# Two queues for the first key and query stacks, and the first group's maxima split ahead of the turn

## Chip, cores and metric

One Trainium2 chip, all eight cores, each with two of the sixteen images. The metric is the device time of the slowest core in microseconds (us), the median of several executions. One execution was also taken with the hardware profiler; durations in this text come from it.

## What is computed

The reference runs two blocks one behind the other on `x` of 16x128x32x32 (1024 positions per image):

```python
qkv = xs @ W_proj + b_proj                       # 8 heads of 16
w = softmax(einsum('bshd,bthd->bsth', q, k) * SCALE)
out = einsum('bsth,bthd->bshd', w, v) @ W_out + b_out + xs

qkv = conv1x1(x)                                 # 384 channels
agg = grouped_conv1x1(depthwise_conv5x5(qkv))
q, k = relu(q), relu(k)                          # heads of 8, of qkv and of agg
out = (v k^T) q / (sum of k . q + EPS)
x + conv1x1(out)
```

The first is softmax attention over 1024 keys, the second linear attention with a 5x5 depthwise convolution.

## The kernel before

**Order.** The order of nearly all work is written out by hand in `SCHEDULE` (line 177): a list of steps, in a front part, 64 slots and a part "behind all attention". Every engine walks the same list (`make_plan`, line 336) and does its share of each step, in that order; semaphores hold an engine until its inputs are there. So where a step stands fixes what is ahead of it on each engine, and an engine that waits holds all its later steps. SyncE issues DMAs in the same order, so it too holds what stands behind a wait.

**Attention.** For precision, queries and keys are each split into three bf16 parts. TensorE projects (`k.0.0`, `q.0.0`, ...: lines 945 to 948), ScalarE copies the result twice (lines 1210 and 1213), GpSimd makes the second and third part in three operations (lines 894 to 901). Twelve `load_stack` steps copy the parts, within SBUF, into stacks of 96 rows (lines 760 to 783): `load_stack.b.quad.k` for the keys of four heads (a quad), `load_stack.b.quad.i` for half `i` of their queries. Each is six transfers: three of the first part, two of the second, one of the third, with a wait ahead of each part. All are issued by SyncE.

The softmax's row maxima come from products of their own (`mx`, 256 in all): TensorE multiplies 128 queries by 512 keys, VectorE takes the maximum (line 1462). There are eleven groups of queries; the first two are 256 wide and belong to the first quad, so they need the same two stacks, the third belongs to the second quad. Only the first group's 16 products don't use the stacks: they work on wide fp32 copies (`kf`, `qf`; line 1146). When a group's maxima are complete (`mx_col`, line 1466), they become three more rows of the query stack, so that the scores come out with the maximum taken off: the step `mxT` turns them by transposes on TensorE (line 982), VectorE negates and splits them into three bf16 rows in four operations (lines 1361 to 1368), and the step `mx_rows` issues one transfer for each of the three (SyncE, line 852). Only then may the group's first `scores` run (wait at line 1163).

A slot has two `scores` (four products each, two PSUM banks each), ScalarE's exponentials of them (line 1278), and usually one `weigh` (eight or sixteen products with the values, line 1193). In between, `osum`, `o_wide`, `den`, `wout` divide and project a finished group.

**Second block.** `qkv`, `rnm` and others follow as soon as attention's output is there. The convolution's taps are shared out by hand: `conv` steps on TensorE, `dve` taps on VectorE (line 1491), and `pool` taps, a product by ScalarE (line 1332) and an addition by GpSimd (line 930).

**The start.** `warm` is a product with no use (line 1130); it keeps TensorE at work. `fills.0` is a transfer on ScalarE's queue that writes ones under the key stack (line 1285). In the front `mxT.0.0` stands directly behind the first group's 16 products and `v.0.0`, ahead of every product of the second group; `mx_rows.0` stands behind five of that group's products; `load_stack.0.1.k` and `load_stack.0.1.0` (second quad) follow in slots 0 and 1. The first product of the third group is the 33rd `mx` in the list, at the end of slot 1. Its wait is for the second quad's two stacks (lines 1151 and 1152). Products behind the 16th use three PSUM banks until the first `weigh`.

## Time and profile before

| | us |
|---|---|
| Median of 3 executions (339.23 to 340.85) | 340.46 |
| The profiled execution, own time | 340.55 |
| Its span, first to last instruction, slowest core | 338.8 |
| Spans of the eight cores | 336.2 to 338.8 |
| TensorE busy | 323.0 (95%) |
| VectorE busy | 289.1 (85%) |
| ScalarE busy | 239.6 (71%) |
| GpSimd busy | 160.4 (47%) |

Times in the profile count from the start of the span. PE is TensorE (PEld its weight loads), DVE VectorE, ACT ScalarE, POOL GpSimd, SPq and ACTq the queues of SyncE and ScalarE that issue DMAs; L1154 is line 1154 of the kernel, and `out<-in` names the tensors that an instruction writes and reads. A releaser behind `<-` is what ended an engine's idle time. The granted clock of TensorE is 1.00 in nearly the whole span, the higher of its two levels.

### The profile page before, as it was taken

Reading aid. Unit: us, or ns where it says so; the run is one execution under the profiler, and the core shown is the slowest. Engines: PE = TensorE matmul, PEld = TensorE weight load, DVE = VectorE, ACT = ScalarE, POOL = GpSimd, SP = SyncE. Lnnn points to the kernel's source line nnn. Section 1 sums busy time; section 2 is a strip of 40 time slices with the busy share of each in tenths; the row PEclk is TensorE's granted clock in tenths of the full one; section 3 lists DMA queues with packets and bytes.
Section 4 is the critical chain, followed back from the end, with each engine's and each line's share of the span. In section 5 each row is a group of like instructions: output and inputs, shape, how many; then the busy total and the mean of one; then the engine's idle time right before and its main releaser. Section 6 shows DMA issues by size and latency. Waiting matters only on the chain.

```text
span 338.8 us, 6677 instructions; the slowest of 8 cores (336.2 to 338.8 us)
## 1 busy us (share of the span) xinstructions
PE 323.0 (95%) x2381; PEld 154.8 (46%) x2381; DVE 289.1 (85%) x516; ACT 239.6 (71%) x369; POOL 160.4 (47%) x146
## 2 busy tenths in 40 slices
PE   7878899999999999999999999998999999999996
PEld 2233534432333333333355443453556566667583
DVE  2678899999987989998898979899986789999954
ACT  1443756475867589997997989696998866657651
POOL 3633347600005013654768396956117658847810
PEclk9999999999999999999999999999999999999999
DMA  5477438000016610010330033000640032000001
GB/s 141 90 100 104 57 60 117 21 0 0 5 8 117 72 49 3 1 49 0 88 72 1 4 78 80 0 3 1 153 96 4 3 87 54 2 0 3 33 32 62
DMA packets 16615, 15.66 MB, mean 46 GB/s; under 512 B 6590, under 2 KB 13126, under 8 KB 16582
## 3 DMA queue, kind: packets, MB, share of 16 engines
q1 hardware_dynamic: 15960, 15.14, 22.6%
q8 instruction: 19, 0.31, 0.5%
q10 hardware_dynamic: 622, 0.10, 0.3%
q14 instruction: 14, 0.11, 0.1%
HBM read 1.76 MB, written 1.05 MB: 8 GB/s over the span
## 4 chain that ended last, share of the span: by engine, by line
PE 61%; DVE 25%; issue 4%; DMA 3%; SPq 3%; POOL 3%; ACT 1%; ACTq 0%; DVEq 0%; POOLq 0%
PE o_ps L1193 15%; PE st L1177 12%; DVE mx_half L1462 11%; PE mxs L1154 10%; DVE dw L1491 7%; PE misc L1041 6%; PE misc L1009 3%; POOL dw L930 3%; DMA bq<-in_L_conv_b_proj 2%; PE misc L1154 1%; PE misc L1003 1%; DMA q_stack<-dw 1%; SPq L782 1%; SPq L779 1%; PE mxs L1146 1%
## 5 line engine op out<-in xcount | busy, mean ns | idle before, releaser
L930 POOL TENSOR_TENSOR dw<-dw,dw_product 128x448 f32<-128x448 f32 (+3 forms) x102 | 121.4, 1203 | 95.7 <-ACT dw_product L1332 82.7
L1462 DVE TENSOR_REDUCE mx_half<-mxs 128x1 f32<-128x512 f32 x216 | 140.1, 680 | 20.2 <-PE mxs L1154 12.6
L1278 ACT ACTIVATE probs<-st 128x1024 f32<-128x1024 f32 x86 | 85.7, 1025 | 28.4 <-PE st L1177 27.3
L1154 PE MATMUL mxs<-k_stack,q_stack 96*128 96x512 bf16 x209 | 75.4, 383 | 5.1 <-DVE mx_half L1462 2.2
L1491 DVE SCALAR_TENSOR_TENSOR dw<-padded,w_dw_sb,dw 128x448 f32<-128x448 f32 (+3 forms) x98 | 76.2, 810 | 3.2 <-POOL dw L930 2.8
L1177 PE MATMUL st<-q_stack,k_stack 99*128 99x256 bf16 (+1 forms) x352 | 73.7, 321 | 0.3 <-ACT probs L1278 0.3
L1332 ACT ACTIVATE dw_product<-padded,w_dw_sb 128x448 f32<-128x448 f32 (+3 forms) x102 | 64.5, 662 | 5.1 <-POOL dw L930 4.8
L1154 PEld LDWEIGHTS mxs<-k_stack,q_stack 96*128 96x128 bf16 x209 | 19.4, 97 | 63.0 <-DVE mx_half L1462 44.2
L1193 PE MATMUL o_ps<-probs,v_sb 128*32 128x256 f32 (+1 forms) x480 | 45.8, 479 | 0.0
L1177 PEld LDWEIGHTS st<-q_stack,k_stack 99*128 99x128 bf16 x352 | 33.0, 98 | 25.7 <-issue 6.8
L1278 ACT ACTIVATE l_raw<-st 128x1024 f32<-128x1024 f32 x21 | 21.5, 1024 | 7.0 <-PE st L1177 6.2
L894 POOL TENSOR_TENSOR dw_product<-dw_product,dw 128x512 f32<-128x512 f32 x8 | 9.2, 1155 | 28.5 <-ACT dw_product L1213 28.5
L1041 PE MATMUL misc<-k_stack,conv_w 128*32 128x288 f32 (+2 forms) x360 | 22.2, 390 | 0.4 <-ACT q_raw L1225 0.3
L1278 ACT ACTIVATE q_agg<-st 128x1024 f32<-128x1024 f32 x21 | 21.6, 1026 | 0.8 <-PE st L1177 0.7
L918 POOL TENSOR_TENSOR conv_w<-own_channel,w_stack 128x1920 f32<-128x1920 f32 x1 | 3.4, 3422 | 37.4 <-DMA w_stack<-w_dw_sb 37.4
L1193 PEld LDWEIGHTS o_ps<-probs,v_sb 128*32 128x32 f32 x480 | 11.7, 108 | 16.9 <-issue 11.2
L1462 DVE TENSOR_REDUCE mx_half<-misc 128x1 f32<-128x512 f32 x27 | 18.4, 682 | 0.9 <-PE misc L1154 0.7
L1193 PE MATMUL o_ps<-l_raw,v_sb 128*32 128x256 f32 (+1 forms) x112 | 19.2, 496 | 0.0
L1193 PE MATMUL o_ps<-q_agg,v_sb 128*32 128x256 f32 (+1 forms) x112 | 19.0, 492 | 0.0
L1041 PEld LDWEIGHTS misc<-k_stack,conv_w 128*32 128x32 f32 x360 | 11.0, 108 | 10.8 <-issue 2.5
L1009 PE MATMUL misc<-x_all,w_qkv_t 128*128 128x512 f32 (+1 forms) x24 | 11.6, 562 | 0.4 <-DVE x_all L1405 0.4
L1154 PE MATMUL misc<-k_stack,q_stack 96*128 96x512 bf16 x27 | 10.3, 381 | 0.0
(241 smaller groups left out, 388.6 us busy)
## 6 DMA issues: line engine op xcount, KB each, us to landing
k_stack<-dw SPq DMA_DIRECT2D x24, 128.0 KB, 4.7
q_stack<-dw SPq DMA_DIRECT2D x48, 64.0 KB, 3.3
...
q_stack<-mx_part SPq DMA_DIRECT2D x18, 2.0 KB
```

What stands on the lines that cost most here:

```text
L894: pool.tensor_tensor(left, left, parts[b][:, PARTS * t, half(i)], ALU.subtract).then_inc(rest_ready, 1)
L918: pool.tensor_tensor(conv_w[:, :, :], own_channel[:, :].unsqueeze(1).broadcast_to(shape), w.unsqueeze(2).broadcast_to(shape), ALU.mult).th ...
L930: pool.tensor_tensor(acc, acc, dw_product[:, adds % PRODUCTS, 0:n], ALU.add).then_inc(pool_adds, 1)
L1009: return pe.matmul(to[:, 0:CHUNKS[b][n][1]], w_qkv_t[:, t, :], y[:, chunk(b, n)], start=True, stop=True)
L1041: ins = pe.matmul(grid(to[32 * j:32 * j + 32, 0:rows * SIDE]), conv_w[:, (j * CT + t) * TAPS + dx, :], image[:, r * rows:r * rows + rows, ...
L1154: pe.matmul(banks[COUNT.bank[step]], q_stack[0:STACK, hf, h, queried], k_stack[0:STACK, b, h, half(kh)], start=True, stop=True).then_inc(m ...
L1177: ins = pe.matmul(to, k_stack[0:STACK + PARTS, b, quad * QUAD + h, tile(kt)], q_stack[:, hf, quad * QUAD + h, at], start=True, stop=True)
L1193: ins = pe.matmul(o_ps[32 * h:32 * h + 32, 0:width(g)], v_sb[:, b, kt, c0:c0 + 32], moving, start=(kt == 0), stop=(kt == KT - 1))
L1278: act.activation(probs_of(s, i), st[:, heads, :], ACT.Exp, scale=SCALE).then_inc(probs_ready, 1)
L1332: act.activation(grid(to), taps_of(b, c, t, tap), ACT.Copy, scale=w_dw_sb[:, t, tap:tap + 1]).then_inc(product_ready, 1)
L1462: dve.tensor_reduce(mx_half[:, g % 2, at, kh:kh + 1], banks[COUNT.bank[step]], AX.X, ALU.max).then_inc(mx_taken, 1)
L1491: ins = dve.scalar_tensor_tensor(out=acc, in0=taps_of(b, c, t, tap), scalar=w, in1=acc, op0=ALU.mult, op1=ALU.add)
```

## The change

- The six transfers of the first quad's first queries, `load_stack.0.0.0`, are issued by ScalarE instead of SyncE (`BY_SCALAR`); `load_stack` becomes a function of the issuing engine.
- For the first group alone, VectorE negates and splits the maxima as columns (128x8) right behind `mx_col`, with four operations; TensorE turns the three parts together, as bf16 products with a bf16 identity `unit_b` (two products of 12 rows); VectorE copies 12x256 to `first_rows` in one operation; SyncE issues one transfer in place of three. `unit_b` is one copy at VectorE's start.
- `SCHEDULE` is written anew. In the front, two warm-ups and then three products, with the SyncE step `load_x.1` among them, stand between `kf.0.1` and `q.0.0` in place of five products. `mxT.0.0` stands behind three products of the second group and `v.0.0`; `mx_rows.0` behind the first two `scores`. The third group's first product is still the 33rd, now behind the first `scores` of slot 2. There are 15 `warm` in place of 14, 104 `dve` taps in place of 101, 103 `pool` in place of 106; all other steps are the same in number.

```diff
@@ -144,6 +144,11 @@
     return QUAD * width(g) // 128
+def row_transfers(g):
+    return sum(PARTS if x else 1 for x in range(g % 2, g + 1, 2))
 def turned_rows(g):
...
@@ -176,157 +181,156 @@
 SCHEDULE = """
 # Front.
-warm*8 load_x.0 warm kf.0.0 qf.0.0 k.0.0 mx*3 k.0.1 mx*3 load_bias kf.0.1 mx*3 fills.0 load_x.1 mx*2 q.0.0 mx*2
-load_stack.0.0.k mx warm mx*2 v.0.0 load_stack.0.0.0 mxT.0.0 v.0.1 q.0.1 warm mx warm mx*2 warm mx*2 mx_rows.0 warm
-mx*2
+warm*2 load_x.0 warm*6 load_bias kf.0.0 qf.0.0 k.0.0 mx*3 k.0.1 mx*3 kf.0.1 warm*2 mx*2 load_x.1 mx q.0.0 warm mx*3
+load_stack.0.0.0 load_stack.0.0.k mx*3 fills.0 warm mx q.0.1 v.0.1 mx*3 v.0.0 mxT.0.0 warm mx*3 warm mx*3
 # Slot 0.
-scores mx*2 load_stack.0.1.k w_qkv.0.0 mx*2 scores
+scores*2 mx_rows.0 mx w_qkv.0.0 load_stack.0.1.k
 # Slot 1.
-scores mx k.1.0 mx weigh mx load_stack.0.1.0 w_proj.0.0 mx scores mx v.1.0 mx*2
+scores k.1.0 mx*2 weigh mx load_stack.0.1.0 w_proj.0.0 scores mx warm mx v.1.0 mx
 # Slot 2.
-scores mx mxT.0.1 scores mx
+scores mx scores mxT.0.1 mx*2 weigh
 # Slot 3.
-scores mx load_rest weigh scores mx*2 mx_rows.1 mx pw_full weigh mx k.1.1 mx*3 q.1.0 mx*2
+scores load_rest mx scores mx_rows.1 mx weigh pw_full mx k.1.1 mx*4 q.1.0 mx*2 o_copy.0
...
 # Slot 50.
-scores*2 mx den.1.1 weigh pool.0.1.1 dve.0.0.0 dve.0.0.1 pool.0.0.1 mx
+scores*2 den.1.1 dve.0.1.1 mx weigh
 # Slot 51.
-scores pool.0.0.2 mx wout.1.0 scores dve.0.1.0 mx*2 qkv.1.0 dve.0.1.0 pool.0.0.2 weigh dve.0.1.0 pool.0.0.1 mx qkv.1.3
-mx dve.0.0.2
+scores pool.0.0.1 dve.0.0.0 pool.0.0.2 mx pool.0.0.1 wout.1.0 dve.0.1.0 mx dve.0.1.0 scores qkv.1.0 mx weigh dve.0.1.0
+pool.0.0.2 mx pool.0.0.1 qkv.1.3 mx
 # Slot 52.
-scores qkv.1.6 scores dve.0.1.0 dve.0.0.2
+scores dve.1.0.0 dve.0.0.2 mx_rows.8 qkv.1.6 mx*2 pool.0.1.0 scores weigh dve.0.0.1 dve.1.0.0 mx o_copy.7
 # Slot 53.
-scores mx*2 o_copy.7 weigh scores mx weigh pool.1.0.0 mx dve.0.0.1*2
+scores dve.0.0.2 scores weigh
...
 """
@@ -475,6 +479,7 @@
+BY_SCALAR = [(0, 0, 0)]
 LOADS = [step[1:] for step in PLAN if step[0] == "load_stack"]
...
@@ -567,6 +572,10 @@
         mx_col = sb("mx_col", [128, 2, QB])
...
         mx_rest = sb("mx_rest", [QB, 2, ROW])
+        first_parts = sb("first_parts", [128, PARTS * QB], BF16)
+        first_rest = sb("first_rest", [128, QB])
+        first_rows = sb("first_rows", [PARTS * QUAD, ROW], BF16)
+        unit_b = sb("unit_b", [128, 128], BF16)
         probs = sb("probs", [128, 2, QUAD, HALF])
...
@@ -646,6 +655,9 @@
         mx_full, mx_col_ready = sem("mx_full"), sem("mx_col_ready")
...
             sem("mx_part0_ready"), sem("mx_part1_ready"), sem("mx_parts_ready"))
...
         mx_rows_loaded = [sem(f"mx_rows_loaded{i}") for i in range(2)]
...
@@ -753,36 +765,35 @@
             return pairs(s, 0) + pairs(s, 1)
+        def load_stack(eng, b, quad, what):
...
+                if n == 0:
+                    eng.wait_ge(part0_ready, split + 1)
+                elif n == order.count(0):
+                    eng.wait_ge(part1_ready, split + 1)
+                elif n == order.count(0) + order.count(1):
+                    eng.wait_ge(parts_ready[SPLITS[split]], 1)
+                if what == "k":
+                    eng.dma_start(k_stack[to, b, heads, :], parts[b][rows, PARTS + part, :]).then_inc(
+                        stack_loaded[b, quad, what], 16)
...
         block = ctx.enter_context(nc.Block())
...
         def _(sp):
...
             sp.dma_start(w_in_sb[:, :], w_in).then_inc(front_loaded, 16)
...
@@ -795,8 +806,8 @@
                         sp.dma_start(b_out_sb[:, :], b_out.rearrange("(c a) -> c a", a=1)).then_inc(mid_loaded, 16)
...
                         sp.dma_start(w_proj_load, w_proj).then_inc(mid_loaded, 16)
-                elif kind == "load_stack":
-                    load_stack(*step[1:])
+                elif kind == "load_stack" and step[1:] not in BY_SCALAR:
+                    load_stack(sp, *step[1:])
                 elif kind == "load_bias":
...
@@ -847,7 +858,12 @@
                     g = step[1]
                     quad, hf, at = group(g)[1], *queries(g)
-                    sp.wait_ge(mx_parts_ready, g + 1)
+                    if g == 0:
+                        wait_unit_free(sp, "mxT", 0, 0)
+                        sp.dma_start(q_stack[STACK:STACK + PARTS, hf, quad * QUAD:quad * QUAD + QUAD, at],
+                                     first_rows[:, :]).then_inc(mx_rows_loaded[0], 16)
+                        continue
+                    sp.wait_ge(mx_parts_ready, g)
                     for i in range(PARTS):
...
@@ -975,7 +991,15 @@
                 if name == "mxT":
...
                     if g == 0:
-                        pe.wait_ge(consts_ready, 1)
+                        pe.wait_ge(unit_b_ready, 1)
+                        pe.wait_ge(first_parts_ready, 1)
+                        rows = PARTS * QUAD
+                        for n in range(FIRST // 128):
+                            ins = pe.matmul(to[0:rows, tile(n)], first_parts[:, n * rows:n * rows + rows], unit_b[:, :],
+                                            start=True, stop=True)
+                        return ins
+                    pe.wait_ge(consts_ready, 1)
                     pe.wait_ge(mx_col_ready, g + 1)
...
@@ -1160,7 +1184,7 @@
                     b, quad = group(g)[0:2]
...
                     if j == 0 and i == 0:
-                        pe.wait_ge(mx_rows_loaded[g % 2], (g // 2 + 1) * PARTS * 16)
+                        pe.wait_ge(mx_rows_loaded[g % 2], 16 * row_transfers(g))
                     if s == 0:
...
@@ -1277,6 +1301,8 @@
                     act.wait_ge(st_full, len(SETS) * s + i + 1)
...
                         probs_ready, 1)
+                elif kind == "load_stack" and step[1:] in BY_SCALAR:
+                    load_stack(act, *step[1:])
                 elif kind == "fills":
...
@@ -1357,14 +1383,17 @@
                     p, n, m = g % 2, turned_rows(g), turned_columns(g)
                     turned = src[0:n, 0:m]
-                    need(dve, mx_rows_loaded[p], g // 2 * PARTS * 16)
+                    if g == 0:
+                        dve.tensor_copy(first_rows[:, :], src[0:PARTS * QUAD, 0:FIRST]).then_inc(dve_freed, 1)
+                        return
+                    need(dve, mx_rows_loaded[p], 16 * row_transfers(g - 2))
                     dve.tensor_scalar(mx_part[0:n, p, 0, 0:m], turned, -1.0, None, ALU.mult).then_inc(mx_part0_ready, 1)
-                    dve.wait_ge(mx_part0_ready, g + 1)
+                    dve.wait_ge(mx_part0_ready, g)
                     dve.scalar_tensor_tensor(out=mx_rest[0:n, p, 0:m], in0=turned, scalar=-1.0, in1=mx_part[0:n, p, 0, 0:m],
...
                     dve.tensor_copy(mx_part[0:n, p, 1, 0:m], mx_rest[0:n, p, 0:m]).then_inc(mx_part1_ready, 1)
-                    dve.wait_ge(mx_part1_ready, g + 1)
+                    dve.wait_ge(mx_part1_ready, g)
                     dve.tensor_tensor(mx_part[0:n, p, 2, 0:m], mx_rest[0:n, p, 0:m], mx_part[0:n, p, 1, 0:m],
...
@@ -1438,6 +1467,8 @@
             sums = v_sb[:, :, :, 0:dims].rearrange("p b k (h d) -> p (b k) h d", d=DH + 1)[:, :, :, DH:DH + 1]
...
             dve.memset(v_sb[:, :, :, dims:VW], 1.0).then_inc(values_ready, 1)
+            dve.wait_ge(const_step, IDENT_STEPS)
+            dve.tensor_copy(unit_b[:, :], ident[:, :]).then_inc(unit_b_ready, 1)
             dve.wait_ge(front_loaded, 16 * WEIGHT_DMAS["front"])
...
@@ -1465,6 +1496,20 @@
                         dve.wait_ge(mx_taken, n + 1)
...
                             mx_col_ready, 1)
+                    if n + 1 == mx_to(1):
+                        n, by_tile = blocks(0), "p (t h) -> p t h"
+                        column, left = [x.rearrange(by_tile, h=QUAD) for x in (mx_col[:, 0, 0:n], first_rest[:, 0:n])]
+                        part = [first_parts[:, 0:PARTS * n].rearrange("p (t i h) -> p t i h", i=PARTS, h=QUAD)[:, :, i, :]
+                                for i in range(PARTS)]
+                        dve.wait_ge(mx_col_ready, 1)
+                        dve.tensor_scalar(part[0], column, -1.0, None, ALU.mult).then_inc(first_part0_ready, 1)
+                        dve.wait_ge(first_part0_ready, 1)
+                        dve.scalar_tensor_tensor(out=left, in0=column, scalar=-1.0, in1=part[0], op0=ALU.mult,
+                                                 op1=ALU.subtract).then_inc(first_rest_ready, 1)
+                        dve.wait_ge(first_rest_ready, 1)
+                        dve.tensor_copy(part[1], left).then_inc(first_part1_ready, 1)
+                        dve.wait_ge(first_part1_ready, 1)
+                        dve.tensor_tensor(part[2], left, part[1], ALU.subtract).then_inc(first_parts_ready, 1)
                 elif kind == "pw_full":
...
```

## Rows read from the trace of the kernel before

**Rows 1.** Busy us by stretch: PE, PEld, DVE, ACT, POOL; clock, DMA share, GB/s.

```profile
40.00:75.00 35.00, 33.36 (x247) 15.22 (x246) 33.20 (x64) 20.93 (x31) 15.36 (x11) 1.00 0.31 51
75.00:225.00 150.00, 149.45 (x959) 58.25 (x958) 133.45 (x237) 123.56 (x165) 67.30 (x53) 1.00 0.18 36
225.00:280.00 55.00, 51.96 (x574) 29.60 (x574) 47.19 (x73) 45.37 (x68) 27.75 (x21) 1.00 0.24 54
280.00:323.00 43.00, 42.63 (x386) 27.95 (x385) 42.33 (x75) 28.56 (x66) 31.31 (x31) 1.00 0.06 17
```

**Rows 2.** Chain that ended last, from 21 to 38 us: start, us, what.

```profile
21.91 0.18 DVE mx_col L1466
...
25.70 0.57 SPq L852
...
26.32 0.63 SPq L779
...
34.25 3.88 DMA q_stack<-dw
```

**Rows 3.** Timeline of SyncE's queue: start, us, instruction, count.

```profile
2.28 1.31 SPq L802 DMA_DIRECT2D bq<-in_L_conv_b_proj  x2
...
18.45 4.35 SPq L782 DMA_DIRECT2D q_stack<-dw  x6
24.29 1.99 SPq L852 DMA_DIRECT2D q_stack<-mx_part  x3
```

**Rows 4.** Timeline of ScalarE and its queue.

```profile
2.61 1.27 ACTq L1264 DMA_DIRECT2D bq<-in_L_conv_b_proj  x2
...
14.52 0.69 ACT L1217 ACTIVATE probs<-st,bq 128x512 f32<-128x512 f32 x1 [0.85 <-PE st L943]
14.53 0.85 ACTq L1285 DMA_DIRECT2D k_stack<-two_ones  x1
17.74 0.69 ACT L1210 ACTIVATE dw<-st,bq 128x512 bf16<-128x512 f32 x1 [2.54 <-PE st L948]
```

**Rows 5.** Timeline of GpSimd, the last operation of the split of `q.0.0`.

```profile
21.03 1.15 POOL L899 TENSOR_TENSOR dw<-dw_product,dw 128x512 bf16<-128x512 f32 x1
```

**Rows 6.** Timeline of TensorE.

```profile
13.36 1.12 PE L943 MATMUL st<-x_all,conv_w 128*128 128x512 f32 x2
...
14.95 0.59 PE L1146 MATMUL mxs<-probs 16*128 16x512 f32 x1
...
16.58 1.13 PE L948 MATMUL st<-x_all,conv_w 128*128 128x512 f32 x2
...
25.88 0.39 PE L1154 MATMUL mxs<-k_stack,q_stack 96*128 96x512 bf16 x1 [1.31 <-DMA q_stack<-dw]
26.11 0.38 PE L1130 MATMUL o_ps<-ident 128*128 128x512 bf16 x1
...
29.16 0.60 PE L1177 MATMUL st<-q_stack,k_stack 99*128 99x256 bf16 x4
...
38.17 0.60 PE L1154 MATMUL mxs<-k_stack,q_stack 96*128 96x512 bf16 x2 [0.64 <-DMA q_stack<-dw]
```

**Rows 7.** Timeline of VectorE.

```profile
22.64 0.41 DVE L1361 TENSOR_SCALAR mx_part<-st 4x256 bf16<-4x256 f32 x1 [0.56 <-PE st L982]
...
26.31 0.69 DVE L1462 TENSOR_REDUCE mx_half<-mxs 128x1 f32<-128x512 f32 x1 [2.05 <-PE mxs L1154]
...
27.52 1.28 DVE L1462 TENSOR_REDUCE mx_half<-mxs 128x1 f32<-128x512 f32 x2
```

**Rows 8.** Two views: landings of `q_stack` (10 to 60 us); TensorE's waits (45 to 75 us).

```profile
DMA to landing us min/median/max: 2.6/3.9/5.5
...
PE mxs L1154 <- DVE mx_half L1462: 1.2, 4, 0.4
```

**Rows 9.** Costliest groups of the page: count, busy us, mean ns of one, idle before.

```profile
L1491 DVE SCALAR_TENSOR_TENSOR dw<-padded,w_dw_sb,dw 128x448 f32<-128x448 f32 (+3 forms) x98 | 76.2, 810 | 3.2 <-POOL dw L930 2.8
```

**Rows 10.** Busy us by stretch, columns as in rows 1.

```profile
22.50:23.00 0.50, 0.50 (x7) 0.50 (x6) 0.36 (x1) 0.00 (x0) 0.00 (x0) 1.00 0.37 76
```

187 lines of the change are left out of this document (90 added, 97 removed).

## Prediction, on record before the change was run

> **What bounds the kernel now.** I first cut the span into stretches by busy time. From 75 to 225 us TensorE is busy 149.45 of 150 us; from 225 to 280 it lacks 3.04 us; from 280 to 323 VectorE is the full engine with 42.33 of 43 us [rows 1]. An engine that is full cannot make up for a late start, so whatever the change does to the first 40 us comes through to the end almost whole. Then I followed the chain of waits through that start. Two joints matter: the first group's rows of maxima, which go from VectorE to SyncE's queue at 24.29, and the first maximum product of the third group at 38.17, for which TensorE waits on the last transfer of the second quad's query stack [rows 2, 3, 6]. That transfer is late because SyncE's queue issues one thing after another: the first quad's queries, the rows of maxima (24.29 to 26.28), then twelve transfers for the second quad, the last issued at 34.25 [rows 2, 3].
>
> **Part 1: the first queries' stack on ScalarE's queue.** SyncE starts these six transfers at 18.45, when the first split of the queries is barely written (ScalarE's copy ends at 18.43), so there is no queue to overtake. They end at 22.80 because the last part is only finished by GpSimd at 21.03 + 1.15 = 22.18 [rows 3, 4, 5]. TensorE reads the stack at 25.88, 3.7 us after that last issue began [rows 6]. So moving the issue saves nothing by itself; only an earlier GpSimd split would. The new order gives a little of that. Before, five maximum products fill TensorE from the end of `kf.0.1` (14.48) to `q.0.0` at 16.58. After, two warm-ups stand there, 0.22 us each (bf16 products of that size start 0.23 apart at 25.88 and 26.11 [rows 6]), then two products and a third that needs the wide keys' second half (ScalarE's copy ends at 14.52 + 0.69 = 15.21 [rows 4]). Products of different heads run side by side, in two passes: the first set before took 1.06 us, from 14.48 to 14.95 + 0.59 [rows 6]. The third starts at 15.21 and ends near 16.3. `q.0.0` starts 0.3 us earlier, and so do its copies, GpSimd's split (21.9) and the last issue.
>
> What ScalarE's queue charges for one issue is not shown for this transfer. The like pair is the small bias load: 1.27 us for two on ScalarE, 1.31 for two on SyncE, so 0.64 and 0.66 each; the dearest is 0.85 for the fills [rows 3, 4]. I take 0.64, as the bias pair is the same transfer on both queues. With it the five earlier issues are out before GpSimd is done, and the stack lands at 25.86 − 0.3 = 25.55. With 0.85 the three first issues end at 21.3, the next two at 23.0, and the stack lands about 1.1 us later. The queue holds ScalarE until about 22.5; the fills, `q.0.1` and both `v` copies behind it are done by about 28, and nothing needs them before the first scores. The Trainium skill's "DMA: Bandwidth & Descriptors", section "Issuing engines are not separate DMA queues", says that issuing from several engines saves only the sequencer's issue time, since the transfers interleave on the same DMA engines. It speaks against this part, and by that rule too the sum stays as it is.
>
> **Part 2: the first group's maxima.** Four VectorE operations behind the turn, the first of 0.41 us [rows 7], become four on 128x8 columns ahead of it; the nearest row is the 0.18 us of the column reduction of like size [rows 2]. I take 0.2 each; they fit in VectorE's wait for the stack (2.05 us before the reduction at 26.31 [rows 7]), so they cost nothing, and if that cover were gone they would cost 0.8. One copy behind the turn replaces them, 12x256 from PSUM, taken as 0.41 like the 4x256 operation [rows 7] (0.18 at the least, as the column reduction; 0.8 if it were as slow as two such operations). The three issues (1.99 us [rows 3]) become one of 0.66. The one-time copy of the identity lies in VectorE's wait for the weights.
>
> By itself that would bring the rows forward by more than 2 us. But in the new order the turn `mxT.0.0` stands behind three products of the second group and `v.0.0`, where before it stood ahead of every product of that group. TensorE works in order, so the turn now waits for the stack: products at 25.55, VectorE's first reduction 0.43 later at 25.98 (25.88 to 26.31 before), three reductions to 27.84 (26.31 to the middle of the pair 27.52 + 1.28 [rows 7]); `v.0.0` and the turn end before that. The copy runs to 28.27, the issue from 28.3 to 28.96. Before, SyncE was through with the rows at 26.28.
>
> **Part 3: who waits behind it.** On SyncE's queue the second quad's keys and queries stand behind the rows. They start at 29.0 instead of 26.32: **2.7 us later** [rows 2]. Their twelve transfers need 11.85 us from the first issue to TensorE's product at 38.17 [rows 2, 6]; that comes at 40.9. Is TensorE there by then? The first scores start when the rows have landed. No row has that time. The first scores at 29.16 did not wait, so it is at most 3.5 us from the last issue at 25.70 [rows 2, 6]; the fastest listed landing in that tensor is 2.6 [rows 8], and a quicker one only lets TensorE wait longer. So scores start between 30.9 and 31.8. From them to the third group's first product it took 9.0 us, of which 0.64 were the wait itself [rows 6], so TensorE arrives at 39.3 to 40.2, and waits. The late first scores are hidden behind the later stack.
>
> At 40.9 one set of scores more is done than at the same joint before (0.60 us [rows 6]), so TensorE is 2.1 us late. From 40 to 75 us TensorE idles 1.64 us and VectorE 1.80 [rows 1]. VectorE is late by the whole 2.7, so at least 0.9 stays; at most all of 2.1. Since 1.2 of TensorE's idle time there are waits for VectorE's maxima [rows 8], which a later VectorE doesn't shorten, I take **2.0 us**.
>
> **Part 4: the re-laid rest.** The slots behind slot 3 hold the same products, scores and weighings. VectorE gets 104 convolution taps instead of 101, GpSimd 103 instead of 106. Three taps at VectorE's mean of 0.81 us [rows 9] are 2.4 us, against 16.5 us of idle VectorE from 75 to 225 alone [rows 1]: no cost while that cover holds, 2.4 without it. Behind all attention there are 51 VectorE taps in both and 34 instead of 33 for GpSimd: no cost, as GpSimd is busy 31.31 of 43 us there [rows 1], and one addition of 31.31/31, 1.0 us, at most. The extra warm-up in slot 1 (0.22) lies inside the wait of part 3.
>
> **Sum.** The profiled execution took 340.55 us, span 338.8 and 1.75 around it; it stands 0.09 above the median of 340.46. 340.55 + 2.0 = 342.55, so I say 342.5, 0.6% above the median. A measurement of this kernel can tell about 0.5% (1.7 us) from no change. The forecast is slower; its own range is 341.4 (only 0.9 stays) to 343.0.
>
> **Rivals.**
>
> *Own ring (no change).* On a queue of its own the last query transfer might not share ordering with the keys still in SyncE's queue, and land in the 2.6 us of the fastest listed one [rows 8] instead of 3.7. Then stack, turn and SyncE's queue are 1.1 us earlier, TensorE is 1.0 late instead of 2.1, and the time is 341.5. For it: on SyncE's queue the queries stand right behind six key transfers of double size. Against: the DMA engines' share is down to 0.37 at 22.5 to 23.0 [rows 10], right behind that last issue, and it still took 3.7 us; the second quad's last took 3.88 [rows 2]. The Trainium skill's "DMA: Bandwidth & Descriptors", section "Queues, rings and completion order", has each DMA engine alternate between its rings by packets; by that rule this rival gains. Chance 0.27.
>
> *Slots 51 to 63 close up (faster).* TensorE's 3.04 us of idle time between 225 and 280 [rows 1] hang on where VectorE's taps stand among `wout.1.0`, `qkv.1.0` and `den`. The new order moves them. It must win back more than 2.0 us to be not slower, 3.7 to be faster by 0.5%, or 2.7 beside the own ring. All of it gives 340.55 + 2.0 − 3.0 = 339.5; with the own ring 338.5. For it: VectorE has 7.8 us of room there. Against: slots 50 to 53 hold ten taps in both orders. Chance 0.22, of which 0.15 for more than 0.5%.
>
> *Dear issue (slower still).* 0.85 us for each issue on ScalarE, stack 1.1 us later, all behind it too: 343.6. For it: the fills' 0.85. Against: the bias pair. Chance 0.13.
>
> **Numbers.** The forecast has 0.38, of which 0.06 fall inside 0.5%. Faster: 0.15. Same: 0.27 + 0.07 + 0.06 = 0.40. Slower: 0.32 + 0.13 = 0.45. The range leaves a tenth at either end: from 338.7, where the close-up joins the own ring, to 344.2, the dear issue with 0.6 for a cover that fails.
>
> **What would show it.** Right: SyncE's single row transfer issued near 28.3, its next stack near 29.0, TensorE idle about 1 to 2 us before the third group's first product near 40.9, and an unchanged gap between stretches behind 75. Wrong: the first group's turn before 26 us, a query stack landed before 24.6, the third group's first product at or before 38.2, or TensorE idle well under 3 us from slot 51 to the end of attention.

## The result, and the profile after

The changed kernel took 347.89 us (median of 4 executions, 346.36 to 351.6), the kernel before on the same chip 339.85 (339.20 to 340.85, 4 executions): a ratio of 1.0219, 95% interval 1.0149 to 1.0288. The prediction was 342.5 with a range up to 344.2. The direction was right, the size was not.

First the spans of the cores (profiled execution of 351.6 us). One core decides the time, and it is not like the others. The other three executions look the same: their slowest cores (344.6 to 347.5 us) are those with the lowest mean clock (0.974 to 0.980).

```profile
core: us from the first to the last instruction, mean granted TensorE clock
...
core 1: 349.9 us, clock 0.970
core 2: 340.7 us, clock 1.000
...
core 4: 340.4 us, clock 1.000
```

Two things have to be told apart: what the new order costs on a core whose TensorE keeps its upper clock (cores 2 and 4), and what falls of the clock add (all others). For both I use one measure, the **lag**: the start of a slot's first exponential, counted from the core's first maximum product, less the same in the kernel before (there every core agrees within 0.4 us with the one I use, core 4). A positive lag is time lost. From slot 19 on the two orders put different work between the same exponentials, so a single slot's lag there tells where the work stands as well as what was lost; the end does not have this. In us:

| changed kernel | slot 0 | slot 3 | slot 6 | slot 12 | slot 18 | slot 47 | slot 55 | end |
|---|---|---|---|---|---|---|---|---|
| core 4, no fall | 0.8 | 2.3 | 3.1 | 3.3 | 3.2 | 4.7 | 1.7 | 3.5 |
| core 2, no fall | 0.8 | 2.5 | 3.4 | 3.6 | 3.5 | 5.1 | 2.0 | 3.6 |
| core 1, three falls | 2.7 | 3.7 | 9.7 | 10.0 | 9.8 | 14.7 | 11.7 | 13.9 |

**A core without a fall.** SyncE's queue on core 4 (start, us, instruction, count; its first maximum product is at 8.1, that of the core in the rows of before at 10.0, so a time of those rows is 1.9 less on this scale):

```profile
25.89 0.83 SPq L863 DMA_DIRECT2D q_stack<-first_rows  x1
26.76 3.94 SPq L787 DMA_DIRECT2D k_stack<-dw  x6
30.74 3.79 SPq L790 DMA_DIRECT2D q_stack<-dw  x6
...
39.06 3.66 SPq L855 DMA_DIRECT2D w_out_pad<-in_L_conv_W_out  x8
```

The rows go out once, at 25.89 (17.8 behind the first maximum product; 14.3 before [rows 3]), and the second quad's stacks follow at 26.76 instead of 26.32 − 1.9 = 24.4 [rows 2]: 2.3 us later. ScalarE and its queue on core 4:

```profile
16.34 4.36 ACTq L790 DMA_DIRECT2D q_stack<-dw  x6
20.73 0.82 ACTq L1311 DMA_DIRECT2D k_stack<-two_ones  x1
```

The six issues with the waits between them take 4.36 us where SyncE took 4.35 [rows 3]; each by itself takes 0.55 to 0.64 us, on SyncE 0.56 to 0.60. TensorE on core 4:

```profile
14.46 1.12 PE L964 MATMUL st<-x_all,conv_w 128*128 128x512 f32 x2
...
23.23 0.39 PE L1178 MATMUL mxs<-k_stack,q_stack 96*128 96x512 bf16 x1 [1.09 <-DMA q_stack<-dw]
...
38.55 0.39 PE L1178 MATMUL mxs<-k_stack,q_stack 96*128 96x512 bf16 x1 [0.90 <-DMA q_stack<-dw]
...
45.91 0.39 PE L1178 MATMUL mxs<-k_stack,q_stack 96*128 96x512 bf16 x1 [0.98 <-DVE mx_half L1493]
```

The first stack is there 15.1 us behind the first maximum product (15.9 before [rows 6]), the third group's first product 30.4 behind it (28.2 before): **2.2 us late at the joint**, where the prediction has 2.7 (40.9 instead of 38.17). One set of scores more is done by then (0.60), so the loss is 1.6 where the prediction has 2.1. At 45.91 TensorE waits for VectorE's maxima, and VectorE on the same core shows that it is short of work earlier and waits for a load later:

```profile
22.01 0.17 DVE L1512 TENSOR_TENSOR first_parts<-first_rest,first_parts 128x8 bf16<-128x8 f32 x1
...
25.45 0.40 DVE L1387 CAST first_rows<-misc 12x256 bf16<-12x256 f32 x1
...
32.07 0.69 DVE L1493 TENSOR_REDUCE mx_half<-o_ps 128x1 f32<-128x512 f32 x1 [1.44 <-PE o_ps L1178]
...
34.34 0.69 DVE L1493 TENSOR_REDUCE mx_half<-mxs 128x1 f32<-128x512 f32 x1 [0.98 <-PE mxs L1178]
...
44.56 0.69 DVE L1519 TENSOR_TENSOR l_agg<-same_head,w_pw_load 128x128 f32<-128x128 f32 x3 [0.91 <-DMA w_out_pad<-in_L_conv_W_out]
```

In slots 0 and 1 VectorE now stands 1.44 and 0.98 us without a maximum to take. In the same stretch of before (core 4 too) its one wait is 0.47 us:

```profile
34.01 0.69 DVE L1462 TENSOR_REDUCE mx_half<-mxs 128x1 f32<-128x512 f32 x1 [0.47 <-PE mxs L1154]
```

**The falls.** Core 1 by stretches of 3 us (columns as in [rows 1]; the first product is at 7.2):

```profile
13.20:16.20 3.00, 3.00 (x14) 1.08 (x13) 2.13 (x4) 1.27 (x2) 1.75 (x3) 1.00 0.68 119
16.20:19.20 3.00, 2.98 (x7) 0.84 (x5) 3.00 (x6) 0.00 (x0) 2.75 (x3) 0.84 1.00 115
19.20:22.20 3.00, 3.00 (x6) 1.09 (x5) 1.96 (x7) 0.01 (x1) 0.00 (x0) 0.50 0.33 65
22.20:25.20 3.00, 3.00 (x13) 2.30 (x13) 0.87 (x2) 2.03 (x6) 1.58 (x2) 0.53 0.08 15
...
25.50:46.00 20.50, 17.58 (x129) 8.97 (x128) 15.02 (x30) 11.40 (x20) 4.06 (x4) 1.00 0.52 69
46.00:53.00 7.00, 3.42 (x6) 1.16 (x7) 5.05 (x8) 0.55 (x1) 3.04 (x3) 0.71 0.81 115
```

The granted clock goes to 0.50, the lower of its two levels (1.2 GHz), from 11.0 us behind the first product on, for 6.8 us; again at 41.7 and at 181.6 us. Ahead of the first fall, which starts at 18.2, TensorE is busy (all but 0.02 us from 16.20 on), but with 16-row maximum products and one warm-up alone. Ahead of the second, which starts at 48.9, it has waited since 45.5 for VectorE's maxima:

```profile
49.40 1.21 PE L1178 MATMUL mxs<-k_stack,q_stack 96*128 96x512 bf16 x2 [3.94 <-DVE mx_half L1493]
```

What core 1 loses against core 4 is 1.4 us at slot 3, 5.2 more at slot 6 and 3.4 more at slot 47, together 10.0 of the 10.4 us between 13.9 and 3.5 at the end. Of the 5.2, 3.0 lie in that wait (3.94 us against 0.98 on core 4), nearly all of it ahead of the fall: the last load that VectorE's `pw_full` step needs landed 3.6 us behind its issue on core 1, 2.2 on core 4. So the falls cost some 7.0 us and the late load 3.0. In this execution six cores fall at 11 to 12.3 us, four at 39 to 42, two at 176 to 182; before, one core did (at 12.2 us, for a lag of 0.2 at the end). A fall comes on some cores and not on others that run the same instructions.

On two of the four chips used below one core in eight falls for 20 to 27 us soon behind the first maximum product in most executions, and the kernel before has cores of that length and mean clock there too (6 to 13 us longer), so experiments are read from cores: the lag, the **steady cores** (mean span of those with a mean clock of 0.995 or more) and the **middle core** (median span of all cores of all executions; executions above 365 us are left out). One fall of 3.4 us leaves a mean clock of 0.995, so a steady core can have had one. The two measures are 340.4 and 341.6 for the changed kernel, 337.2 and 337.1 for the profiled execution of before, and the middle core of the kernel before is at 336.9 to 337.2 on the other chips.

### The profile page after: what moved, and what is told of

It reads as the page before. It is cut to its first block, busy times and chain, and to the rows that moved or that the text cites. A ratio compares the mean times of both kernels' runs of the same rounds, so it can differ in the third digit from the quotient of the medians.

```text
span 349.9 us, 6681 instructions; the slowest of 8 cores (340.0 to 349.9 us)
## 1 busy us (share of the span) xinstructions
PE 332.9 (95%) x2382; PEld 158.9 (45%) x2382; DVE 289.8 (83%) x521; ACT 236.3 (68%) x366; POOL 158.6 (45%) x146
## 4 chain that ended last, share of the span: by engine, by line
PE 77%; DVE 9%; SPq 7%; DMA 2%; issue 2%; ACT 2%; POOL 1%; POOLq 0%; ACTq 0%
PE o_ps L1217 14%; PE st L1201 13%; PE mxs L1178 12%; PE misc L1065 7%; DVE mx_half L1493 5%; PE misc L1033 3%; SPq L842 3%; PE misc L1178 2%; PE misc L964 2%; PE st L1170 1%; PE misc L1027 1%; PE misc L1048 1%; SPq L787 1%; DMA k_stack<-padded 1%; PE misc L1154 1%
## 5 line engine op out<-in xcount | busy, mean ns | idle before, releaser
L946 POOL TENSOR_TENSOR dw<-dw,dw_product 128x448 f32<-128x448 f32 (+3 forms) x102 | 119.5, 1185 | 101.1 <-ACT dw_product L1358 89.9
L1493 DVE TENSOR_REDUCE mx_half<-mxs 128x1 f32<-128x512 f32 x216 | 140.3, 680 | 20.9 <-PE mxs L1178 14.3
L1178 PE MATMUL mxs<-k_stack,q_stack 96*128 96x512 bf16 x209 | 76.5, 394 | 7.4 <-DVE mx_half L1493 6.5
L1358 ACT ACTIVATE dw_product<-padded,w_dw_sb 128x448 f32<-128x448 f32 (+3 forms) x102 | 63.4, 655 | 6.4 <-POOL dw L946 6.1
L1065 PE MATMUL misc<-k_stack,conv_w 128*32 128x288 f32 (+3 forms) x400 | 26.9, 416 | 0.0
L1217 PEld LDWEIGHTS o_ps<-probs,v_sb 128*32 128x32 f32 x480 | 11.9, 110 | 15.9 <-issue 10.4
L1065 PEld LDWEIGHTS misc<-k_stack,conv_w 128*32 128x32 f32 x400 | 13.1, 115 | 12.3 <-issue 3.2
L1319 ACT COPY o_sb<-o_ps 128x256 f32<-128x256 f32 (+1 forms) x11 | 5.2, 469 | 15.5 <-PE o_ps L1217 15.4
L1234 ACT ACTIVATE dw<-misc,bq 128x512 bf16<-128x512 f32 x6 | 4.1, 691 | 15.1 <-PE misc L964 15.1
```

The source lines that it names most:

```text
L946: pool.tensor_tensor(acc, acc, dw_product[:, adds % PRODUCTS, 0:n], ALU.add).then_inc(pool_adds, 1)
L1065: ins = pe.matmul(grid(to[32 * j:32 * j + 32, 0:rows * SIDE]), conv_w[:, (j * CT + t) * TAPS + dx, :], image[:, r * rows:r * rows + rows, ...
L1178: pe.matmul(banks[COUNT.bank[step]], q_stack[0:STACK, hf, h, queried], k_stack[0:STACK, b, h, half(kh)], start=True, stop=True).then_inc(m ...
L1217: ins = pe.matmul(o_ps[32 * h:32 * h + 32, 0:width(g)], v_sb[:, b, kt, c0:c0 + 32], moving, start=(kt == 0), stop=(kt == KT - 1))
L1358: act.activation(grid(to), taps_of(b, c, t, tap), ACT.Copy, scale=w_dw_sb[:, t, tap:tap + 1]).then_inc(product_ready, 1)
L1493: dve.tensor_reduce(mx_half[:, g % 2, at, kh:kh + 1], banks[COUNT.bank[step]], AX.X, ALU.max).then_inc(mx_taken, 1)
```

## Experiments

**The parts alone.** First the split ahead of the turn with one row transfer, in the order of before and on SyncE's queue; then the queue alone in the kernel before; then the undo of the queue.

```diff
 # split alone: the changed kernel, and
-BY_SCALAR = [(0, 0, 0)]
+BY_SCALAR = []
 # and the whole order of before
```

> The kernel before with its own schedule and SyncE's queue for all stacks; only the first group's maxima are split ahead of the turn and go in one transfer. Theory 'order': with the turn ahead of the second group this part alone brings SyncE's next stacks forward by 1.5 to 1.8 us, the 0.64 us wait for the third group's first product goes, and the time is 0.3 to 0.8 us below the kernel before: 339.1 to 339.6, no fall of the clock added. Rival: the split itself (four operations, a wait of TensorE for them) costs, and the time is 341 or more.

349.44 us (348.01 to 394.22) against 348.08. Steady cores 337.0 (19 of 24), middle core 337.2. Two cores without a fall lag −0.7 and −0.4 at the end; five fall at 13.4 to 14.0 us and lag 0.4 to 0.6. So the split gains half a microsecond, and a fall takes a whole one back: the forecast of no fall added was wrong.

```diff
 # queue alone: the kernel before, with the changed load_stack and
+BY_SCALAR = [(0, 0, 0)]
-load_stack.0.0.k mx warm mx*2 v.0.0 load_stack.0.0.0 mxT.0.0
+load_stack.0.0.0 load_stack.0.0.k mx warm mx*2 v.0.0 mxT.0.0
```

> The kernel before with one part of the change alone: the first queries' stack issued by ScalarE's queue, its step right behind q.0.0; split, turn, rows and the rest as before. Read on the cores whose clock stays at its upper level (0.995 or more): 337.0 us before, 340.4 with the whole change. Theory (the queue is worth nothing by itself): 337.0, within 0.5. Rival 1 (own ring): the stack lands 0.5 to 1.1 us earlier behind its last issue and the cores come to 336.0 to 336.5. Rival 2 (ScalarE held by its issues): the copies behind the issues come up to 4 us later, v.0.0's among them, and the cores come to 338 or more.

344.70 us against 348.26. Steady cores 337.5 (28 of 32), middle core 337.5 against 337.1, lag within 0.3 of zero from slot 4 to the last slot, on every core until a later fall. **Nothing by itself**, as part 1 had it; both rivals fall.

```diff
 # undo of the queue: the changed kernel with BY_SCALAR = [] and
-load_stack.0.0.0 load_stack.0.0.k mx*3
+load_stack.0.0.k load_stack.0.0.0 mx*3
```

> The changed kernel with the first queries' stack back on SyncE's queue, and the first keys' transfers ahead of it there, as before; all else as changed. Theory (the queue move is worth 0.3 to 0.5 us, as the stack landed 3.2 instead of 3.7 us behind its last issue): undisturbed cores 340.4 to 341.0, first scores within 0.6 us of the changed kernel's. Rival (the key transfers hold the queries back in SyncE's queue, and the move was needed): 341.5 or more, first scores over 1 us later.

347.35 us against 348.26; steady cores 340.1, middle core 340.6 against the change's 341.6. First scores lag 1.2 to 2.8 us on cores that fall ahead of them, as in the changed kernel (1.1 to 2.7). The move was not needed in this order either. An earlier undo left the two steps in the changed order:

> The changed kernel, with the first queries' stack issued by SyncE again, schedule unchanged. Theory 'order': the queue is worth nothing either way; the second group's first product stands 15.0 to 15.4 us behind the first maximum product (15.1 in the changed kernel), the third group's at 30.3 to 30.8 (30.4), the time 346 to 350 as in the changed kernel. Rival 'queue': ScalarE held by the issues is what costs; then the time falls to 341 or less. Second rival 'own ring': the queue is worth about 1 us, the second group's first product comes at 16 and the third group's at 31.4.

357.09 us against 348.08, middle core 347.9. That was another kernel than meant: in the change's order the queries stand ahead of the keys, and on one queue they hold the keys back until the queries' split is done. SyncE's queue there:

```profile
16.09 5.26 SPq L790 DMA_DIRECT2D q_stack<-dw  x6
21.39 3.71 SPq L787 DMA_DIRECT2D k_stack<-dw  x6
```

The first scores come 9 us late. The queue's move is what this order of the two steps needs, no gain in itself.

**The turn.** In the changed kernel the turn stands behind three products of the second group; here ahead of them.

```diff
-q.0.1 v.0.1 mx*3 v.0.0 mxT.0.0 warm
+q.0.1 v.0.1 mxT.0.0 mx*3 v.0.0 warm
```

> The changed kernel, with the first group's turn moved ahead of the three products of the second group, as it stood before. Theory 'order': SyncE has the rows near 15 us behind the first maximum product instead of 17.8, the second quad's stacks start 2.8 us earlier, the third group's first product comes at 28 or before (30.4 in the changed kernel, 28.2 before), and an undisturbed core ends 330 us or less behind its first maximum product (332.3 in the changed kernel, 328.7 before). With the falls of the clock left as they are, the time is 343 to 347. Rival: if another transfer or ScalarE holds the third group, its first product stays at 30.4 and the time at 346 to 350.

350.04 us against 348.08; steady cores 338.7, middle core 339.7 against 341.6. Every profiled core falls at 10.6 to 12.2 us or earlier; those with the shortest falls (3.4 us) lag 1.9 at slot 12 and 1.2 to 1.6 at the end. In the changed kernel a core with one such fall lags 3.7 at slot 12. So the turn's place is worth 1.7 to 1.9 us, near the size of part 3, and yet some 1.7 us of lag (with that fall in it) stay at slot 6, although TensorE no longer waits for the second stacks.

**What stays.** I took the wait at `pw_full` (0.91 us above) for it and moved that step:

```diff
-scores load_rest mx scores mx_rows.1 mx weigh pw_full mx k.1.1 mx*4
+scores load_rest mx scores mx_rows.1 mx weigh mx k.1.1 mx*4
-scores mx scores mx*3 weigh
+scores mx scores pw_full mx*3 weigh
```

> The changed kernel with pw_full (VectorE's step that waits for the last of the rest's loads, behind the second quad's stacks on SyncE's queue) moved from slot 3 to slot 4, some 3 us later; nothing else. Theory (the lag grows from 2.2 us at the third group's first product to 3.1 at slots 6 and 7 because VectorE waits 0.91 us at this step, and TensorE's maxima behind it 0.98 instead of 0.21): on cores without a fall of the clock the exponentials of slots 12 to 18 lag 2.5 us behind the kernel before instead of 3.3, undisturbed cores come to 339.6 instead of 340.4, and falls of the clock at 39 to 42 us behind the first maximum product go. Rival (the wait only changes its place): lag 3.3, cores at 340.4.

354.86 us against 349.64; middle core 342.7. The one core without a fall lags 3.1 at slot 6, 3.4 at slot 12: **this theory fell.** VectorE and, below, TensorE on core 7:

```profile
49.28 1.64 DVE L1519 TENSOR_TENSOR l_agg<-same_head,w_pw_load 128x128 f32<-128x128 f32 x3
```

```profile
52.18 0.39 PE L1178 MATMUL mxs<-k_stack,q_stack 96*128 96x512 bf16 x1 [1.37 <-DVE mx_half L1493]
```

The step no longer waits, and TensorE waits 1.37 us for maxima behind it all the same: VectorE is behind with maxima, wherever its other work stands. The falls at 39 to 42 us are gone (0 of 8 cores, 4 in the changed kernel), so that half held. The profiles of the six runs that keep `pw_full` in slot 3 of the changed order (the one with more warm-ups left out) say more: on 21 of their 48 cores TensorE waited 0.94 to 3.94 us for maxima right behind that step, and 11 of these fell within 5 us of it; on the other 27 it waited less and none fell. Then the turn, `pw_full` and `v.0.0` together:

```diff
-load_stack.0.0.0 load_stack.0.0.k mx*3 fills.0 warm mx q.0.1 v.0.1 mx*3 v.0.0 mxT.0.0 warm
+load_stack.0.0.0 load_stack.0.0.k v.0.0 mx*3 fills.0 warm mx q.0.1 v.0.1 mxT.0.0 mx*3 warm
 # and pw_full as above
```

> The changed kernel with three steps moved: the turn ahead of the second group's first three products, v.0.0 between the maxima as before, pw_full from slot 3 to slot 4. Theory (2.2 us at the third group's first product from the turn, 0.8 from pw_full, the clock's falls from the stretch without full products): lag at slots 12 to 18 on cores without a fall within 0.5 us of 0, undisturbed cores at 337.0 to 337.8, middle core under 338.2 instead of 341.6, no falls 11 to 12 us behind the first maximum product. Rival (something else of the new order in slots 0 to 6 costs too): lag of 1 us or more, middle core above 338.2.

353.49 us against 349.64; steady cores 340.0, middle core 340.1. Cores without a fall (1, 2, 5) lag 0.8 to 1.0 at slot 3, 2.2 to 2.5 at slot 6 and 2.5 to 2.8 at slot 12. The rival was right: something else in slots 0 to 6 costs. VectorE on core 5 shows the same two waits as the changed kernel:

```profile
31.57 0.69 DVE L1493 TENSOR_REDUCE mx_half<-o_ps 128x1 f32<-128x512 f32 x1 [1.44 <-PE o_ps L1178]
...
33.84 0.69 DVE L1493 TENSOR_REDUCE mx_half<-mxs 128x1 f32<-128x512 f32 x1 [0.98 <-PE mxs L1178]
```

**Two causes beside each other.** The diff shows them: slot 0 is `scores*2` and one maximum where before it had four around its scores, and `k.1.0` follows the copy of the weights with no maximum between. At the end of slot 3 the new order has done two maxima fewer (44 and 46, counted in the two orders), 2 × 0.60 us of VectorE. So the old slots 0 to 18, first behind the changed front, then behind the front with turn and `v.0.0` as in the run before:

```diff
-scores*2 mx_rows.0 mx w_qkv.0.0 load_stack.0.1.k
+scores mx_rows.0 mx load_stack.0.1.k w_qkv.0.0 mx scores
 # and slots 1 to 18 of before
```

> The changed kernel's front (turn behind three products, late second stacks) with the order of before in slots 0 to 18, two maxima fewer in slot 0 since the front has done them; slots 19 on as changed. Theory (two causes lie beside each other, each alone worth about 2.2 us: the late stacks at the third group's first product, and slots 0 to 2, where VectorE waits 1.44 and 0.98 us for maxima and is then behind in slots 3 to 6): with the late stacks left, cores without a fall of the clock lag 1.7 to 2.5 us at slots 12 to 18, at least 0.6 less than the changed kernel's 3.1 to 3.4. Rival (the slots are not a cause): 3.1 to 3.4 stays.

> As the run before, but with the turn ahead of the second group's first three products and v.0.0 between the maxima in the front, so both causes are gone. Theory (two causes beside each other): cores without a fall lag at most 0.5 us behind the kernel before at slots 12 to 18, where the front repaired alone left 2.2 to 2.5; such cores end at 337.0 to 338.0 and the middle core under 338.5. Rival (a third cause in the front): lag of 1 us or more.

With the late stacks left: 346.87 us against 339.27, ratio 1.0196 (1.0158 to 1.0235), middle core 342.4. No core is free of falls; the least disturbed (core 5, one fall behind the joint, at 30.4 us) lags 2.8 to 2.9 at slots 4 to 18, above the 1.7 to 2.5 expected and 0.5 to 0.8 under the changed kernel at slot 12. TensorE on core 5 at the third group's first product:

```profile
37.74 0.60 PE L1178 MATMUL mxs<-k_stack,q_stack 96*128 96x512 bf16 x2 [2.58 <-DMA q_stack<-dw]
```

It is there earlier and waits 2.58 us for the stack, 1.9 more than before [rows 6]: the late stacks alone hold it. With both repaired: **340.19 us against 339.27, ratio 1.0017 (0.9991 to 1.0044)**, steady cores 336.2, middle core 336.4 against 336.9, lag −0.1 to −0.9 at slots 4 to 18 on the seven cores that have not fallen by then. VectorE and TensorE on core 5:

```profile
31.32 0.69 DVE L1493 TENSOR_REDUCE mx_half<-mxs 128x1 f32<-128x512 f32 x1 [0.24 <-PE mxs L1178]
32.64 0.69 DVE L1493 TENSOR_REDUCE mx_half<-mxs 128x1 f32<-128x512 f32 x1 [0.63 <-PE mxs L1178]
```

```profile
35.21 0.60 PE L1178 MATMUL mxs<-k_stack,q_stack 96*128 96x512 bf16 x2 [0.34 <-DMA q_stack<-dw]
```

With the slots left the lag is 2.2 to 2.8, with the late stacks left 2.8 (one fall in it), with both 3.1 to 3.6, with neither none: they cover each other, and so undoing one gives back far less than its size. The runs exchange slots 0 to 18 as one; that it is slots 0 to 2 is read from VectorE's waits there and from the lag, which is complete by slot 6, and was not tried alone.

**The rest.** The changed kernel up to slot 18 with slots 19 on of before (no short diff: the two orders have done the same steps there but for one warm-up).

> The changed kernel up to slot 18, and from slot 19 to the end the order of before (both orders have done the same steps by then, but for one warm-up). Undisturbed cores stand at 340.4 with the whole change. Theory (the joint of part 3 costs 2.2 and the re-laid rest adds 1.2): 339.2. Rival (all of it is lost in front of slot 19, and the rest only carries it): 340.4, within 0.5. A third reading (the old rest suits the late front worse than its own): above 341. The clock's falls at 11 to 12 us behind the first maximum product should stay in all three, those at 175 us go by the theory that the rest's order brings them.

351.63 us against 348.26; steady cores 341.8, middle core 342.8. On core 2 (one early fall) the lag is 3.8 at slot 12 and 3.9 from slot 19 to the end. The old rest carries the lag unchanged; all of it is lost ahead of slot 19, as the rival had it. In span these cores are above the rival's 340.4, within the third reading's "above 341": few are free of a fall, and the new rest is the better one by some tenths (last run below). The falls near 175 us do not show with this rest.

**The clock.** First I tried to hold it with 19 more warm-ups among the products ahead of the three falls (11 of them in the front and slot 2, the rest in slots 3 and 39):

```diff
-load_stack.0.0.0 load_stack.0.0.k mx*3 fills.0 warm mx q.0.1
+load_stack.0.0.0 load_stack.0.0.k warm*2 mx warm*2 mx warm*2 mx fills.0 warm*3 mx q.0.1
 ...
```

> The changed kernel, with 16 warm-up products more: eight between the last ten maximum products of the first group, three ahead of the third group's first product, three in slot 3, five in slot 39 (three of those 19 replace none and one warm-up of the front is kept, so 16 to 19 stand where TensorE waits anyway). Theory 'clock': what the changed kernel loses beyond 3.5 us comes from stretches at the lower clock level, which follow stretches in which TensorE has little but products of 16 rows or waits. Then no core falls to the lower level near 11 to 12, 39 to 42 and 175 to 182 us behind its first maximum product, every core's mean clock is 0.995 or more, the end stands 332 to 333 us behind the first maximum product on every core, and the time is 342 to 343. Rival 'order alone': the clock only follows and costs nothing, and the time stays at 346 or more.

360.98 us against 348.08, ratio 1.0518 (1.0381 to 1.0654). The falls got longer (10.2 us and more on five cores), and even steady cores took 345.3. TensorE on core 1:

```profile
17.31 1.12 PE L1170 MATMUL o_ps<-probs 16*128 16x512 f32 x2
18.36 0.61 PE L1154 MATMUL misc<-ident 128*128 128x512 bf16 x2
18.90 1.12 PE L1170 MATMUL st<-probs 16*128 16x512 f32 x2
```

The warm-ups part maxima that ran side by side: one with its two warm-ups takes 1.6 us (17.31 to 18.90), where a set of three maxima side by side took 1.06 (part 1). Then without new work, `v.0.0` (full products) back between the maxima:

```diff
-load_stack.0.0.0 load_stack.0.0.k mx*3 fills.0 warm mx q.0.1 v.0.1 mx*3 v.0.0 mxT.0.0
+load_stack.0.0.0 load_stack.0.0.k v.0.0 mx*3 fills.0 warm mx q.0.1 v.0.1 mx*3 mxT.0.0
```

> The changed kernel with v.0.0 (full 128-row products) between the maxima, right behind the step of the stack, where the kernel before has it, and no longer behind the second group's first three products. Theory (the clock falls 11 to 12 us behind the first maximum product because TensorE does only 16-row products and waits after q.0.0): these falls show on at most 1 of 8 profiled cores instead of 5 or 6, and the middle core of all comes from 341.6 to 340.6. Rival (the falls come from the waits alone, whatever the products): 5 or more cores still fall, the middle core stays at 341.6 or goes above it, as ScalarE's copy of v.0.0 now stands ahead of others.

352.40 us against 348.26; middle core 341.1 against 341.6. No core falls at 10 to 15 us any more, but four do at 19 us, so the middle core gains 0.5 and not the 1.0 expected. Over all profiles, 41 of 56 cores fall at 10 to 15 us in the seven runs with the changed kernel's place of `v.0.0` and no more warm-ups there, and none of 24 in the three runs with `v.0.0` back between the maxima. Core 6, the stretch from 9 us behind the first product on:

```profile
17.40:20.40 3.00, 3.00 (x16) 1.22 (x14) 2.73 (x5) 0.00 (x0) 2.66 (x3) 1.00 1.05 118
```

The reverse in the kernel before:

```diff
-v.0.0 load_stack.0.0.0 mxT.0.0 v.0.1 q.0.1 warm
+load_stack.0.0.0 mxT.0.0 v.0.1 q.0.1 v.0.0 warm
```

> The kernel before with v.0.0 moved from in front of the first queries' stack to behind q.0.1, nothing else, so that only maxima, a warm-up and waits follow q.0.0, as in the changed kernel. Theory (this gap brings the clock's fall): 5 or more of 8 profiled cores fall 10 to 13 us behind the first maximum product instead of 1, the middle core rises by 0.5 to 2 us above 337.0. Rival (the gap is not what decides): at most 2 of 8 fall, the middle core stays at 337.0 within 0.4, as v.0.0 then lies in TensorE's wait for the stack.

347.16 us against 349.64. Seven of eight cores fall at 10.7 to 13.2 us (one before; three in the queue-alone run on this chip), the middle core is 337.7 against 337.2: the gap brings the falls, both ways. TensorE on core 2 waits there, and its fall starts at 20.9, inside the wait:

```profile
22.09 0.59 PE L982 MATMUL misc<-ident,mx_col 128*4 128x128 f32 x2 [2.08 <-DVE mx_col L1466]
```

**Better than both?** Both parts of the change in the order of before, then the same with TensorE's wait ahead of the turn filled, then that with the new rest from slot 19.

```diff
-load_stack.0.0.k mx warm mx*2 v.0.0 load_stack.0.0.0 mxT.0.0 v.0.1 q.0.1 warm mx
+load_stack.0.0.0 load_stack.0.0.k mx warm mx*2 v.0.0 mxT.0.0 v.0.1 q.0.1 warm mx
 # filled:
+load_stack.0.0.0 load_stack.0.0.k mx warm mx*2 v.0.0 v.0.1 mxT.0.0 q.0.1 warm*5 mx
```

> Both parts of the change, the split ahead of the turn with one transfer and ScalarE's queue, in the order of before (the stack's step right behind q.0.0). Theory (the parts add up: split alone 0.4 to 0.7 us better on cores without a fall, queue alone nothing): exponentials of slots 12 to 18 on cores without a fall 0.4 to 0.8 us ahead of the kernel before, such cores at 336.4, and the middle core at 336.5 to 337.2, as falls of the clock at 13 to 14 us behind the first maximum product take 1.1 back. Rival (the issues hold ScalarE and the two parts together lose): 337.5 or more.

344.26 us against 349.64; steady cores 336.5, middle core 336.8. Cores without a fall lag −0.9 to −1.0 at slot 12; four fall at 12.4 to 14.3 us and lag −0.1 to 1.0. TensorE on core 4, the last line at the lower clock:

```profile
21.52 0.37 PE L1000 MATMUL st<-unit_b,first_parts 128*12 128x128 bf16 x2 [1.80 <-DVE first_parts L1513]
21.82 2.08 PE L970 MATMUL st<-w_in_sb,x_all 128*128 128x128 f32 x8
```

> Both parts of the change in the order of before, with v.0.1 ahead of the turn (in the 1.80 us in which TensorE waits for VectorE's split) and four more warm-ups behind q.0.1 (in its wait for the stack). Theory (the clock falls 12 to 14 us behind the first maximum product because of this wait): these falls show on at most 1 of 8 profiled cores instead of 5, cores without a fall keep 0.7 to 0.9 us ahead of the kernel before at slots 12 to 18, the middle core comes to 336.3 instead of 336.8. Rival (the falls do not hang on this wait, or the fill delays the turn): 3 or more fall, or the cores come to 337 and more.

340.11 us against 339.27, ratio 0.9991 (0.9969 to 1.0013). In the profiled execution **no core falls** at 10 to 15 us or later until the end, 85 of 88 core-spans of all are steady, middle core 336.3 against 336.9, lag −0.6 to −1.0. This is another chip than that of the run before; that it has such falls too is shown by the old-slots run there (five of eight cores at 10.4 to 12.3 us), and the run below has none at 10 to 15 us on a third chip. The same place:

```profile
19.03 1.06 PE L970 MATMUL st<-w_in_sb,x_all 128*128 128x128 f32 x8
21.00 0.27 PE L1000 MATMUL st<-unit_b,first_parts 128*12 128x128 bf16 x2 [0.91 <-DVE first_parts L1513]
```

> The run with the wait ahead of the turn filled, up to slot 18, and from slot 19 on the order of the changed kernel, whose rest takes 0.8 to 1.0 us off the lag on cores without a fall (front and slots repaired: 0.5 to 0.9 ahead at slot 18, 1.0 to 1.6 ahead at the end). Theory (the two gains add up): 0.7 to 1.0 us ahead of the kernel before at slot 18 and 1.5 to 2.0 at the end on such cores, the middle core at 335.6; of the time some of it is lost on cores that fall at 171 us (1.6 us each): 338.0 to 338.8 against 339.3. Rival (more cores fall at 171 us than the gain is worth): 339 or more.

342.75 us against 340.88, ratio 1.0002 (0.9974 to 1.0029). Cores without a fall lag −0.9 at slot 18 and −0.8 to −1.8 at the end (−0.6 to −1.0 in the run above), so the new rest does gain some 0.6; three of eight fall at 171 us and end at +0.9 to +2.6. The middle core stays at 336.4. No version beats the kernel before in the time of the slowest core; the filled one is 0.6 us ahead on the middle core.

## Why the prediction was wrong

**What bounds: right.** A late start passes to the end: with the old rest the lag is 3.9 from slot 19 to the end.

**Part 1: right.** The queue alone gives a lag within 0.3 us of zero. `q.0.0` came 0.3 us earlier, an issue on ScalarE costs what it does on SyncE (0.55 to 0.64 us against the 0.85 of *dear issue*), and the queue-alone run shows no earlier stack (15.8 us behind the first product on core 0, 15.9 before), so *own ring* did not come either. In the changed kernel the stack was 0.4 us earlier than forecast (15.1 behind the first product instead of 25.55 − 10.0): its last transfer landed 3.1 us behind its issue instead of 3.6. The queue alone left it at 3.6, so this is of the new order; more is not shown. The rule cited there from the Trainium skill's "DMA: Bandwidth & Descriptors", section "Issuing engines are not separate DMA queues", agrees with the trace of the queue alone (the lag above).

**Part 2: right.** Four operations of 0.17 us each inside a wait, the copy 0.40, the turn behind the stack's products, the single issue 0.83 instead of 0.66.

**Part 3: right in the wait, wrong in what follows it.** The second stacks are issued 2.3 us late (2.7 forecast), TensorE waits 0.90 for them, and the loss there is 1.6 (2.1 forecast). The step that failed is the next one, that 2.0 of this stays and nothing joins it. Part 3 took the stretch from the first scores to the joint over from before (9.0 us), and **part 4** counted the instructions of the slots behind slot 3 ("the same products, scores and weighings"); neither looked at the order in slots 0 to 2, which leaves VectorE idle for 2.4 us where it was for 0.47 before. On a core without a fall the two make 3.1 to 3.4 us of lag at slot 6 and 3.5 to 3.6 at the end. By itself this would have given about 339.85 + 3.5 = 343.4 (an estimate), inside the range, but by two causes where the forecast has one.

**The rest of part 4 and the close-up.** The rival *slots 51 to 63 close up* did come in its own stretch. Core 4 of the changed kernel by stretches:

```profile
75.00:225.00 150.00, 148.84 (x932) 56.40 (x930) 133.50 (x237) 117.44 (x157) 60.96 (x47) 1.00 0.16 35
225.00:280.00 55.00, 53.82 (x606) 31.15 (x606) 46.50 (x78) 47.70 (x71) 30.46 (x23) 1.00 0.22 51
280.00:323.00 43.00, 41.97 (x377) 27.99 (x377) 40.90 (x72) 29.32 (x68) 31.86 (x33) 1.00 0.08 21
```

TensorE's idle time from 225 to 280 goes from 3.04 us [rows 1] to 1.18, and the lag from 4.7 at slot 47 to 1.7 at slot 55. But TensorE has 0.6 us more of idle time in each of the two other stretches (150 − 148.84 against 0.55, 43 − 41.97 against 0.37), and VectorE, 42.33 of 43 us busy before, is now idle for 2.1 of them. From slot 19 (3.4) to the end (3.5) nothing is left of the gain on this core. The rival counted the gain in its own stretch alone.

**The missing step: the clock.** Not a term of the sum, no rival and no sign in the list spoke of it, though [rows 1] show a granted clock of 1.00. This is the step that put the result outside the range: the sum lets TensorE run at its upper level on every core. The falls account for most of the other 4.5 us (347.89 − 343.4, by that estimate): the slowest of eight cores gathers the most of them, some 7.0 us in the profiled execution. Part 2 mentions `v.0.0` only as work in front of the turn. With it gone from between the maxima, seven maxima and two warm-ups are all that stands between `q.0.0` and `q.0.1`; the two runs with `v.0.0` moved, one in each kernel, show that this stretch brings the falls at 11 to 13 us, and the run with the wait filled that a wait in the same place does so too. Those at 39 to 42 us went with the move of the `pw_full` step and show only where TensorE waited behind it. Those near 175 us show on 18 of 80 profiled cores with the new rest and on 2 of 56 with the old (and on none of 8 with the warm-ups); what in the rest brings them was not tried.
